# Graph attention with a residual: part of the mask offsets by transfer, and the finish of a block moved from GpSimd to VectorE, ScalarE and a transfer

## The chip, the core and the metric

One core of one Trainium2 chip. The metric is the device time of one execution in microseconds (us), the median of three runs for the kernel before.

## What is computed

x is (8192, 128) in float32, adj (8192, 8192) in int32 with entries 0 and 1. The reference, cut to what matters:

```python
h = relu(layernorm(x))
x_tan = logmap0(h)                              # h scaled per row
wh1, wh2 = x_tan @ a[:D], x_tan @ a[D:]
e = leaky_relu(wh1 + wh2.T, 0.2)                # 8192 x 8192
scores = where(adj > 0, e, -9e15)
x_tan_prime = softmax(scores, axis=1) @ x_tan
out = x + proj(expmap0(x_tan_prime))            # per row: tanh of the norm, and a scale
```

A row without a neighbour gets equal weights, that is the mean over all rows.

## The kernel before

**Tiling.** The 8192 rows of the output are 16 blocks (NB) of 512 rows (four pieces r of 128). For each block the program goes through the 8192 columns in 64 steps (ST) of 128 columns; 16 steps (SQ) are a quarter (NQ = 4 a block). A step holds the scores transposed: 128 columns on the partitions, 512 rows along the free dimension. The step's number over all blocks is g, within its block j.

**One step.** TensorE makes the mask offset in a PSUM bank (mb, five banks): four bf16 products of a 128x128 tile of the mask with diag, the rows' offsets on a diagonal (L858, `mask_step`). In a D step (7 of 16, `D_OF_16`) VectorE then takes max(a8row, nb8) plus that offset into t_sb, a ring of three (L668, `step`), and ScalarE's exp reads t_sb. In the other nine (A steps) ScalarE first writes a relu of the scores into the bank (L408, `score`), the mask products are summed on top of it, and exp reads the bank. Exp (L421, `exp_step`) writes p_sb, a ring of four: exp g waits for product g - 4. Four float32 products of p_sb with v (128 columns of values and one of ones, L872, `product_step`) add up the block's 512 rows in three PSUM banks that rotate (acc).

**Order.** Every engine works its list in the order written. TensorE takes steps in pairs: ahead of the products of g - 1 and g it makes the masks of g + 3 and g + 4; a mask of an A step waits for that step's relu. ScalarE issues the relu of g + 4 behind exp g. VectorE has, between its D steps, the preparation of the block after: row maxima over the masked scores (L603, `row_max`, four a quarter, 128x2048 each), and two pairs of masks a quarter (L614, `make_mask`: the minimum of the entries and 1). Near the end of a block `row_stats` makes the next block's offsets and diag (L640 to L660).

**Entries.** GpSimd issues the loads of adj (L322), cast from int32 to bf16, into adj_sb, which holds four pieces; `make_mask` reads adj_sb and writes the ring s_sb of six quarters (QRING). A load waits until the masks of the pieces before were made. In the first block ScalarE makes the masks (L395).

**The finish of a block** runs during the next one. ScalarE copies the sums out of PSUM behind the exps of j = 2 and 3 (L431); GpSimd adds the mean for rows without neighbours (L331, L334), divides by the sum of weights (L339), squares (L342), takes an inverse root by three Newton steps (L348 to L354), scales (L361) and adds x (L363), with small steps on VectorE between them (L673 to L699) and a tanh on ScalarE (L436). SP loads x and stores the block, each behind the wait for GpSimd's result. The finish of the last block is VectorE's (L757 to L790).

## Time and profile before

| | |
|---|---|
| median of 3 runs | 1298.25 us (1297.0 to 1298.58) |
| the profiled execution, its own time | 1297.11 us |
| its span, first to last instruction | 1295.3 us |
| mean granted TensorE clock | 0.989 of full |
| busy: TensorE, VectorE, ScalarE, GpSimd | 1246.2, 1107.6, 1101.5, 447.1 us |
| moved by DMA | 153.10 MB written, 118 GB/s |

The span is one profiled execution; its own time is 1.8 us longer than the span. Some 100 us are preparation (layer norm, logarithmic map, the first block's masks and maxima), some 10 us at the end are the last block's finish, and what lies between are the 16 blocks. Busy shares are means over these stages; a quarter or a block by itself is cut out by windows of time.

### The profile page before, as it was taken

Reading aid. Unit: us, or ns where it says so; the run is one execution under the profiler, and the core shown is the slowest. Engines: PE = TensorE matmul, PEld = TensorE weight load, DVE = VectorE, ACT = ScalarE, POOL = GpSimd, SP = SyncE. Lnnn points to the kernel's source line nnn. Section 1 sums busy time; section 2 is a strip of 40 time slices with the busy share of each in tenths; the row PEclk is TensorE's granted clock in tenths of the full one; section 3 lists DMA queues with packets and bytes.
Section 4 is the critical chain, followed back from the end, with each engine's and each line's share of the span. In section 5 each row is a group of like instructions: output and inputs, shape, how many; then the busy total and the mean of one; then the engine's idle time right before and its main releaser. Section 6 shows DMA issues by size and latency. Waiting matters only on the chain.

```text
span 1295.3 us, 32147 instructions
## 1 busy us (share of the span) xinstructions
PE 1246.2 (96%) x12689; PEld 1230.8 (95%) x12689; DVE 1107.6 (86%) x1582; ACT 1101.5 (85%) x1802; POOL 447.1 (35%) x570
## 2 busy tenths in 40 slices
PE   6767999999999999999999999999999999999997
PEld 6666999999999999999999999999999999999996
DVE  7698989998999899898989899898989899899323
ACT  7895888888888888888888888888888888888885
POOL 1111124262443424262443335253353325253110
PEclk9978999999999999999999999999999999999999
DMA  9666576666666675667666676676657766672000
GB/s 231 111 139 129 107 133 118 129 119 134 127 122 126 117 151 107 131 121 146 111 123 129 130 135 119 120 135 133 121 110 144 126 128 121 125 136 54 2 17 9
DMA packets 64919, 153.10 MB, mean 118 GB/s; under 512 B 5312, under 2 KB 29952, under 8 KB 64768
## 3 DMA queue, kind: packets, MB, share of 16 engines
q0 software_dynamic: 36864, 134.23, 56.5%
q1 hardware_dynamic: 27904, 16.81, 5.1%
q8 instruction: 99, 1.62, 0.5%
q14 instruction: 52, 0.43, 0.1%
HBM read 281.02 MB, written 4.23 MB: 220 GB/s over the span
## 4 chain that ended last, share of the span: by engine, by line
PE 89%; issue 3%; ACT 3%; DVE 2%; DMA 2%; SPq 0%; POOL 0%; DVEq 0%; ACTq 0%; POOLq 0%
PE acc L872 71%; PE mb L858 17%; ACT s_sb L395 1%; DMA adj_sb<-in_adj_dram 1%; ACT mb L408 1%; DMA v<-in_x_dram 1%; ACT v L458 0%; DVE junk L603 0%; ACT s_sb L466 0%; SPq L237 0%; DVE p_sb L603 0%; DVE v L598 0%; PE acc L812 0%; DVE ob L539 0%; POOL adj_sb L322 0%
## 5 line engine op out<-in xcount | busy, mean ns | idle before, releaser
L872 PE MATMUL acc<-v,p_sb 128*128 128x129 f32 x8192 | 1027.5, 279 | 0.8 <-ACT p_sb L421 0.8
L872 PEld LDWEIGHTS acc<-v,p_sb 128*128 128x128 f32 x8192 | 956.5, 192 | 1.1 <-ACT p_sb L421 1.1
L603 DVE CUSTOM_DVE_ANT_0 junk<-s_sb,brow 128x2048 bf16<-128x2048 bf16 x248 | 574.2, 2315 | 0.0
L668 DVE SCALAR_TENSOR_TENSOR t_sb<-a8row,nb,mb 128x512 f32<-128x512 f32 x448 | 331.9, 741 | 156.0 <-PE mb L858 154.6
L421 ACT ACTIVATE p_sb<-mb,pbias 128x512 f32<-128x512 f32 x576 | 386.5, 678 | 65.0 <-PE acc L872 60.1
L421 ACT ACTIVATE p_sb<-t_sb,bias 128x512 f32<-128x512 f32 x448 | 321.9, 718 | 100.8 <-DVE t_sb L668 82.1
L408 ACT ACTIVATE mb<-a8row,rbias 128x512 f32<-128x512 f32 x576 | 392.0, 681 | 0.0
L322 POOL DMA_DIRECT2D adj_sb<-in_adj_dram x256 | 138.6, 545 | 612.1 <-DVE s_sb L614 556.0
L858 PE MATMUL mb<-diag,s_sb 128*128 128x128 bf16 x4096 | 316.5, 220 | 12.4 <-DVE diag L660 6.8
L858 PEld LDWEIGHTS mb<-diag,s_sb 128*128 128x128 bf16 x4096 | 273.2, 98 | 22.3 <-ACT mb L408 8.0
L614 DVE TENSOR_SCALAR s_sb<-adj_sb 128x4096 bf16<-128x4096 bf16 x120 | 150.9, 1259 | 3.5 <-DMA adj_sb<-in_adj_dram 3.5
L361 POOL TENSOR_TENSOR ob<-vb,fs 128x512 f32<-128x512 f32 x15 | 43.3, 2884 | 103.5 <-DVE fs L699 103.5
L339 POOL TENSOR_TENSOR vb<-acc_sb,fs 128x512 f32<-128x512 f32 x15 | 43.0, 2868 | 19.2 <-DVE fs L673 19.2
L351 POOL TENSOR_TENSOR fs<-fs 128x4 f32<-128x4 f32 x45 | 39.1, 869 | 3.5
L331 POOL TENSOR_TENSOR fm<-musum,flag 128x516 f32<-128x516 f32 x15 | 36.5, 2433 | 0.1
L812 PEld LDWEIGHTS acc<-avec,s_sb 128*128 128x128 f32 x128 | 28.9, 331 | 7.5 <-ACT s_sb L466 7.5
L812 PE MATMUL acc<-avec,s_sb 128*128 128x2 f32 x128 | 28.6, 345 | 5.0 <-ACT s_sb L466 5.0
L395 ACT ACTIVATE s_sb<-adj_sb 128x2048 bf16<-128x2048 bf16 x16 | 30.6, 1915 | 2.0 <-DMA adj_sb<-in_adj_dram 1.9
L363 POOL TENSOR_TENSOR ob<-ob,xb 128x512 f32<-128x512 f32 x15 | 31.2, 2079 | 1.2
L342 POOL TENSOR_TENSOR sq<-vb 128x512 f32<-128x512 f32 x15 | 27.6, 1843 | 1.2
L806 PE MATMUL mb<-ident,v 128*128 128x128 f32 x64 | 17.3, 430 | 10.9 <-ACT v L458 10.9
L334 POOL TENSOR_TENSOR acc_sb<-acc_sb,fm 128x516 f32<-128x516 f32 x15 | 19.3, 1284 | 24.0 <-ACT acc_sb L431 22.9
(122 smaller groups left out, 346.4 us busy)
## 6 DMA issues: line engine op xcount, KB each, us to landing
adj_sb<-in_adj_dram POOLq DMA_DIRECT2D x256, 512.0 KB, 6.9
v<-in_x_dram SPq DMA_DIRECT2D x8, 512.0 KB, 7.3
a8row<-a_rows_dram SPq DMA_DIRECT2D x16, 256.0 KB, 7.0
xb<-in_x_dram SPq DMA_DIRECT2D x16, 256.0 KB, 9.6
out_dram<-ob SPq DMA_DIRECT2D x15, 256.0 KB, 5.7
out_dram<-ob SPq DMA_DIRECT2D x2, 128.0 KB, 1.9
avec<-in_att_dram SPq DMA_DIRECT2D x2, 0.5 KB, 3.5
a_rows_dram<-tr_a SPq DMA_DIRECT2D x1, 32.0 KB, 6.3
```

The lines of the kernel that those rows point to most:

```text
L322: G.dma_start(adj_sb[:, r * QW:(r + 1) * QW], adj[b * BLK + r * P:b * BLK + (r + 1) * P, k * QW:(k + 1) * QW]).then_inc(adj_in[r], 16)
L339: G.tensor_tensor(vb[:, :, :], acc_sb[:, :, 0:D], over_rows(fs[:, 0, :], D), ALU.mult).then_inc(vb_ok, 1)
L361: chain(G.tensor_tensor(ob[:, :, :], vb[:, :, :], over_rows(fs[:, 10, :], D), ALU.mult))
L395: nc.scalar.activation(mask_at(item // R, r), adj_sb[:, r * QW:(r + 1) * QW], ACT.Sign).then_inc(signs_act, 1)
L408: nc.scalar.activation(mb[g % BANKS][:, :], a8row[:, b % 2 * BLK:b % 2 * BLK + BLK], ACT.Relu, bias=rbias[:, j:j + 1]).then_inc(score_ok, 1)
L421: nc.scalar.activation(p_sb[:, g % 4, :], source, ACT.Exp, bias=offset).then_inc(exp_ok, 1)
L603: V.tensor_tensor_reduce(product, mask_at(item // R, r), brow[:, k * QW:(k + 1) * QW], 1.0, -1.0, ALU.mult, ALU.max, pm[:, r, k:k + 1]).th ...
L614: V.tensor_scalar(mask_at(item // R, r, 2), adj_sb[:, r * QW:(r + 2) * QW], 1.0, None, ALU.min).then_inc(signs, 1)
L668: V.scalar_tensor_tensor(t_sb[:, d % 3, :], a8row[:, b % 2 * BLK:b % 2 * BLK + BLK], nb8[:, j:j + 1], mb[g % BANKS][:, :], ALU.max, ALU.ad ...
L812: last = T.matmul(ab_ps[:, t, :], u_t[:, t * P:(t + 1) * P], avec[:, :], start=True, stop=True)
L858: last = T.matmul(mb[g % BANKS][:, r * P:(r + 1) * P], mask_at(g // SQ, r)[:, j % SQ * P:(j % SQ + 1) * P], diag[:, b % 2 * BLK + r * P:b ...
L872: last = T.matmul(acc[:, c:c + DV], p_sb[:, g % 4, r * P:(r + 1) * P], v[:, j, :], start=(j == 0 and r % 2 == 0), stop=True, skip_group_ch ...
```

## The change

Four of the 16 steps of a quarter are now T steps (`T_OF_16`: 5, 8, 11, 13). They have no mask product on TensorE. VectorE multiplies the mask of four column tiles with the rows' offsets, one row to a partition (`scale`, four instructions a quarter, into sc), a DMA transpose on SP's queue turns these 512 KB round (`transpose`, into mt, two buffers), and VectorE's `step` reads the offset from mt instead of PSUM. D steps are two instead of seven (0 and 3), A steps ten instead of nine.

The loads of adj go straight into the ring s_sb, a quarter (four pieces) at a time, and masks are made in place; a load waits until the ring's quarter was used up by TensorE and by `scale`. adj_sb goes.

The finish of a block: VectorE takes the sums out of PSUM together with the mean for rows without neighbours (`fin_sums`, behind its second step); ScalarE squares the undivided sums with a sum along the row (`squares`, ahead of exp j = 9) and later scales them into ob (`scaled_sums`, ahead of exp j = 45); the division goes into the small factors; a transfer of GpSimd's queue adds x into ob in place (`add_x`). Of GpSimd's arithmetic the root is left. VectorE's order within a quarter is new (`dve_block`), and the banks of PSUM go round over the 12 steps that have a mask product. The sum for the mean is taken in acc instead of a mask bank.

The diff, cut ("..." marks what is left out):

```diff
     QRING = 6
-    D_OF_16 = (0, 2, 4, 6, 9, 11, 13)
+    D_OF_16 = (0, 3)
+    T_OF_16 = (5, 8, 11, 13)
+    V_OF_16 = D_OF_16 + T_OF_16
+    TC = len(T_OF_16)
+    MC = (SQ - TC) * P
     BANKS, LEAD, AHEAD = 5, 3, 4
-    SAVE_AT, TANH_AT = (2, 3), 37
+    SQUARES_AT, TANH_AT, SCALED_AT = 9, 39, 45
     CONSTANTS = (0.5, 1.5)
...
+        def tile_of(g):
+
+            k = g % 16
+            if is_t(g):
+                return SQ - TC + T_OF_16.index(k)
+            return k - sum(t < k for t in T_OF_16)
+
...
+            def transpose(q):
+
+                sp.wait_ge(scaled, q + 1)
+                if q >= 2:
+                    sp.wait_ge(t_ok, v_upto((q - 1) * SQ))
+                sp.dma_start_transpose(mt[:, q % 2, :, :], sc[:, :]).then_inc(mt_in[q % 2], 16)
...
+            for b in range(NB):
+                transpose(b * NQ + 1)
+                if 0 < b < NB - 1:
+                    scores(b + 1)
+                transpose(b * NQ + 2)
+                transpose(b * NQ + 3)
+                if b > 0:
+                    store(b - 1)
+                if b + 1 < NB:
+                    transpose(b * NQ + 4)
+                else:
+                    sp.dma_start(xb[:, :, :], rows(x, b)).then_inc(xb_in, 16)
...
+            def load(q):
+
+                if q >= NB * NQ:
+                    return
+                b, k = q // NQ, q % NQ
+                if q >= QRING:
+                    pool.wait_ge(masked, d_upto((q - QRING + 1) * SQ))
+                    pool.wait_ge(summed, a_upto((q - QRING + 1) * SQ))
+                    pool.wait_ge(scaled, q - QRING + 1)
+                for r in range(R):
+                    G.dma_start(mask_at(q, r), adj[b * BLK + r * P:b * BLK + (r + 1) * P, k * QW:(k + 1) * QW]
+                                ).then_inc(adj_in[(q * R + r) % (QRING * R)], 16)
...
+            def add_x(done):
+
+                pool.wait_ge(ob_mul, done)
+                G.dma_start(ob[:, :, :], x[(done - 1) * BLK:done * BLK, :].rearrange("(r p) d -> p r d", p=P),
+                            accum_op=ALU.add).then_inc(ob_ok, 16)
...
-            load(20, 4)
             for b in range(NB):
 
-
-                item = (b + 1) * NQ * R
-                load(item + 8, 2)
                 if b > 0:
-                    empties(b)
-                    weighted(b)
-                load(item + 10, 4)
+                    load(b * NQ + 5)
+                load(b * NQ + 6)
                 if b > 0:
                     root(b)
-                load(item + 14, 4)
+                load(b * NQ + 7)
                 if b > 0:
-                    finish(b)
-                load(item + 18, 6)
+                    add_x(b)
+                load(b * NQ + 8)
 
...
+            def squares(done):
+
+                act.wait_ge(acc_out, 2 * done)
+                for r in range(R):
+                    last = nc.scalar.activation(sq[:, r, :], acc_sb[:, r, 0:D], ACT.Square,
+                                                accum_out=fs[:, 11, r:r + 1])
+                last.then_inc(sq_ok, 1)
+
+            def scaled_sums(done):
+                act.wait_ge(gain_ok, done)
+                if done > 1:
+                    act.wait_ge(out_ok, 16 * (done - 1))
+                for r in range(R):
+                    last = nc.scalar.activation(ob[:, r, :], acc_sb[:, r, 0:D], ACT.Copy, scale=fs[:, 10, r:r + 1])
+                last.then_inc(ob_mul, 1)
...
+                    if b > 0 and j == SQUARES_AT:
+                        squares(b)
                     if b > 0 and j == TANH_AT:
                         tanh(b)
+                    if b > 0 and j == SCALED_AT:
+                        scaled_sums(b)
...
-                    if b > 0 and j in SAVE_AT:
-                        save_acc(b - 1, SAVE_AT.index(j))
...
-                                ).then_inc(signs, 1)
+                wait_entries(dve, item)
+                wait_entries(dve, item + 1)
+                of = mask_at(item // R, item % R, 2)
+                V.tensor_scalar(of, of, 1.0, None, ALU.min).then_inc(signs, 1)
+
+            def scale(q):
+
+                if q >= NB * NQ:
+                    return
+                if q > 0:
+                    dve.wait_ge(mt_in[(q - 1) % 2], 16 * ((q - 1) // 2 + 1))
+                for r in range(R):
+                    last = V.tensor_scalar(sc[:, r * TC * P:(r + 1) * TC * P], mask_at(q, r)[:, MC:QW],
+                                           rs[:, 4, r:r + 1], None, ALU.mult)
+                last.then_inc(scaled, 1)
 
             maxima = [NQ * R]
...
+                scores, t = a8row[:, b % 2 * BLK:b % 2 * BLK + BLK], t_sb[:, n % 3, :]
+                if n >= 3:
+                    dve.wait_ge(exp_ok, v_at(n - 3) + 1)
+                if is_d(g):
+                    dve.wait_ge(masked, d_upto(g) + 1)
+                    offsets = bank(g)[:, :]
+                else:
+                    q, c = g // SQ, T_OF_16.index(g % 16)
+                    dve.wait_ge(mt_in[q % 2], 16 * (q // 2 + 1))
+                    offsets = mt[:, q % 2, :, :].rearrange("p (r c) k -> p r c k", c=TC)[:, :, c, :]
+                    scores, t = scores.rearrange("p (r k) -> p r k", k=P), t.rearrange("p (r k) -> p r k", k=P)
+                V.scalar_tensor_tensor(t, scores, nb8[:, j:j + 1], offsets, ALU.max, ALU.add).then_inc(t_ok, 1)
+
+            x2, y = fs[:, 2, :], fs[:, 4, :]
...
+            def fin_sums(done, pair):
+
+                if pair == 0:
+                    dve.wait_ge(first_ok, done)
+                    if 1 < done < NB:
+                        dve.wait_ge(ob_mul, done - 1)
+                else:
+                    dve.wait_ge(pv_ok, done * ST)
+                for r in (2 * pair, 2 * pair + 1):
+                    c = bank_of(done - 1, pair) + r % 2 * DV
+                    last = V.scalar_tensor_tensor(acc_sb[:, r, :], musum[:, :], flag[:, (done - 1) % 2, r:r + 1],
+                                                  acc[:, c:c + DV], ALU.mult, ALU.add)
+                last.then_inc(acc_out, 1)
...
+            def finish(b, k, slot):
+
+                if (k, slot) == (0, 1):
+                    fin_sums(b, 0)
+                    fin_sums(b, 1)
+                if (k, slot) == (0, 2):
+                    fin_den(b)
+                if (k, slot) in ((1, 0), (1, 1)):
+                    fin_squares(b, slot)
+                if (k, slot) in ((1, 2), (1, 3)):
+                    fin_seed(b, slot - 2)
+                if (k, slot) == (2, 2):
+                    fin_norm(b)
+                if (k, slot) in ((2, 4), (2, 5)):
+                    fin_gain(b, slot - 4)
...
+                        if b > 0:
+                            finish(b, k, slot)
+                        if slot == 0:
+                            if (b, k) != (0, 0):
+                                next_max(item + 1)
+                            else:
+                                make_mask(item)
+                        if slot == 1:
+                            make_mask(item + 2)
+                            if b == 0 and k < 2:
+                                next_max(NQ * R + k)
+                        if slot == 2:
+                            next_max(item + 2)
+                        if slot == 3:
+                            next_max(item + 3)
+                        if slot == 4 and k < NQ - 1:
+                            scale(b * NQ + k + 1)
+                            make_mask(item + 4)
+                        if slot == 4 and k == NQ - 1:
+                            if b + 1 < NB:
+                                row_stats(b + 1, 0)
+                                row_stats(b + 1, 1)
+                            make_mask(item + 4)
+                            if b + 1 < NB:
+                                row_stats(b + 1, 2)
+                                row_stats(b + 1, 3)
+                            scale(b * NQ + k + 1)
+                        if slot == 5:
+                            next_max(item + 4)
 
...
-                b, j = g // ST, g % ST
...
+                if is_t(g):
+                    return
```

## Rows read from the trace of the kernel before

**Rows 1.** Page, busy us, share of the span and instructions of each engine:

```profile
PE 1246.2 (96%) x12689; PEld 1230.8 (95%) x12689; DVE 1107.6 (86%) x1582; ACT 1101.5 (85%) x1802; POOL 447.1 (35%) x570
```

**Rows 2.** Windows: the four quarters of one block; busy us, (records), clock, DMA share, GB/s:

```profile
core 0: us, PE busy (x) PEld busy (x) DVE busy (x) ACT busy (x) POOL busy (x), PEclk, DMA share, GB/s
700.20:718.60 18.40, 18.40 (x194) 18.30 (x193) 16.64 (x21) 16.04 (x28) 10.59 (x8) 1.00 0.68 125
...
sum 73.50, PE 73.39 PEld 72.81 DVE 66.52 ACT 63.89 POOL 29.65; mean PE 18.35 PEld 18.20 DVE 16.63 ACT 15.97 POOL 7.41
```

**Rows 3.** Timeline, TensorE near the end: start us, busy us, engine, line, what, xcount:

```profile
1276.19 0.61 PE L858 MATMUL mb<-diag,s_sb 128*128 128x128 bf16 x8
...
1278.48 0.61 PE L858 MATMUL mb<-diag,s_sb 128*128 128x128 bf16 x8
...
1278.93 2.00 PE L872 MATMUL acc<-v,p_sb 128*128 128x129 f32 x16
...
1280.77 0.39 PE L858 MATMUL mb<-diag,s_sb 128*128 128x128 bf16 x4
```

**Rows 4.** Timeline of ScalarE:

```profile
722.08 0.72 ACT L421 ACTIVATE p_sb<-t_sb,bias 128x512 f32<-128x512 f32 x1 [1.03 <-DVE t_sb L668]
722.71 0.67 ACT L408 ACTIVATE mb<-a8row,rbias 128x512 f32<-128x512 f32 x1
723.32 1.24 ACT L421 ACTIVATE p_sb<-mb,pbias 128x512 f32<-128x512 f32 x2
724.46 0.69 ACT L408 ACTIVATE mb<-a8row,rbias 128x512 f32<-128x512 f32 x1
```

**Rows 5.** Timeline of VectorE, third and fourth quarter of the same block:

```profile
747.52 2.70 DVE L603 CUSTOM_DVE_ANT_0 junk<-s_sb,brow 128x2048 bf16<-128x2048 bf16 x1
...
753.69 1.21 DVE L614 TENSOR_SCALAR s_sb<-adj_sb 128x4096 bf16<-128x4096 bf16 x1
754.83 0.73 DVE L668 SCALAR_TENSOR_TENSOR t_sb<-a8row,nb,mb 128x512 f32<-128x512 f32 x1
755.48 2.28 DVE L603 CUSTOM_DVE_ANT_0 junk<-s_sb,brow 128x2048 bf16<-128x2048 bf16 x1
...
757.69 0.73 DVE L668 SCALAR_TENSOR_TENSOR t_sb<-a8row,nb,mb 128x512 f32<-128x512 f32 x1
```

**Rows 6.** Groups by line and form: shapes xcount, busy us, mean ns, idle before:

```profile
L614 DVE TENSOR_SCALAR s_sb<-adj_sb 128x4096 bf16<-128x4096 bf16 x120 | 150.9, 1259 | 3.5 <-DMA adj_sb<-in_adj_dram 3.5
...
L490 ACT ACTIVATE v<-v,st 128x128 f32<-128x128 f32 x52 | 15.3, 440 | 0.0
...
L660 DVE TENSOR_SCALAR diag<-identb,rs 128x128 bf16<-128x128 bf16 x64 | 11.8, 247 | 0.0
...
L787 DVE SCALAR_TENSOR_TENSOR ob<-vb,fs,xb 128x128 f32<-128x128 f32 x4 | 1.1, 348 | 0.0
L763 DVE SCALAR_TENSOR_TENSOR acc_sb<-musum,flag,acc 128x129 f32<-128x129 f32 x4 | 1.1, 342 | 5.7 <-PE acc L872 5.7
```

**Rows 7.** Transfers by line: xcount, KB each, median us from issue to landing:

```profile
adj_sb<-in_adj_dram POOLq DMA_DIRECT2D x256, 512.0 KB, 6.9
...
xb<-in_x_dram SPq DMA_DIRECT2D x16, 256.0 KB, 9.6
out_dram<-ob SPq DMA_DIRECT2D x15, 256.0 KB, 5.7
```

**Rows 8.** Page, DMA queues: packets, MB, share of 16 engines:

```profile
q0 software_dynamic: 36864, 134.23, 56.5%
q1 hardware_dynamic: 27904, 16.81, 5.1%
```

**Rows 9.** Timeline around the first steps:

```profile
101.59 2.36 DVE L614 TENSOR_SCALAR s_sb<-adj_sb 128x4096 bf16<-128x4096 bf16 x2
...
111.14 1.23 DVE L614 TENSOR_SCALAR s_sb<-adj_sb 128x4096 bf16<-128x4096 bf16 x1 [3.46 <-DMA adj_sb<-in_adj_dram]
...
114.41 0.40 PE L858 MATMUL mb<-diag,s_sb 128*128 128x128 bf16 x4 [3.15 <-ACT mb L408]
```

More of the change, by code:

```diff
@@ L131, in gat_kernel @@
         a_in = sem("a_in")
-        adj_in = [sem(f"adj_in{r}") for r in range(R)]
+        adj_in = [sem(f"adj_in{i}") for i in range(QRING * R)]
+        scaled = sem("scaled")
+        mt_in = [sem(f"mt_in{i}") for i in range(2)]
         consts = sem("consts")
@@ L681, in fin_seed, with fin_squares @@
+            def fin_den(done):
+                dve.wait_ge(acc_out, 2 * done)
+                counted(V.reciprocal(fs[:, 0, :], acc_sb[:, :, D]))
+            def fin_squares(done, stage):
+                if stage == 0:
+                    dve.wait_ge(sq_ok, done)
+                after(links[0])
+                counted(V.tensor_tensor(fs[:, 11, :], fs[:, 11, :], fs[:, 0, :], ALU.mult))
             def fin_seed(done, stage):
@@ new lines, in dve_block @@
+                    item = (b + 1) * (NQ * R) + R * k
+                    for slot in range(len(V_OF_16)):
+                        step(b * ST + k * SQ + V_OF_16[slot])
+                        if b > 0:
[3 more added lines that the diff above has]
+                                next_max(item + 1)
+                            else:
+                                make_mask(item)
[21 more added lines that the diff above has]
+                            next_max(item + 4)
@@ L746, in _ @@
                 row_stats(0, stage)
-            for item in (NQ * R, NQ * R + 2):
-                make_mask(item)
+            scale(0)
             dve.wait_ge(mu_ok, 1)
```

268 lines of the change are left out of this document (96 added, 172 removed).

## Prediction

> **What bounds the kernel now.** I read the shares of the page first: TensorE is busy 96% of the span, VectorE 86%, ScalarE 85% [rows 1]. Shares mix the 100 us of preparation with the main loop, so next I cut one block of 64 steps out in quarters of 16 steps: of 73.50 us TensorE is busy 73.39, VectorE 66.52, ScalarE 63.89, and in its first quarter the granted clock is 1.00 and the DMA engines' share 0.68 [rows 2]. So the main loop is TensorE's alone. Its timeline gives the beat: a pair of steps takes 2.29 us (1276.19 to 1278.48), eight mask products are 0.61 and four 0.39, so the mask part of a step is worth 0.22 us [rows 3]. Sixteen such blocks make almost all of the span.
>
> **TensorE's part.** Four of 16 steps (the T steps 5, 8, 11, 13) lose their mask products: 256 of 1024 steps x 0.22 = 56.3 us less. No pair of steps loses both, so the switch between products and masks stays. A quarter falls from 18.30 (eight pairs of 2.29) to 17.42. That is the gain; the rest asks what of it the other engines let through.
>
> **ScalarE.** From start to next start an exp of a T or D step takes 0.63, a relu 0.61, an exp from PSUM 0.57 [rows 4]. Before: 9 x 1.18 + 7 x 0.63 = 15.0 a quarter. After, ten steps need relu and exp: 10 x 1.18 + 6 x 0.63 = 15.6 of 17.42, and a block gains four Square and four scaled Copy. A Copy of 128x128 with a scale per row is the form of L490: 15.3 us for 52, 0.294 each [rows 6], so 1.18 for four. Square with a sum is in no row: at least 0.294; at most a Copy's whole 0.44 and as much as half of that again for the sum, 0.63; I take 0.4, nearest to the Copy, 1.6 for four (1.2 to 2.5).
> These two bursts meet a short lead. On TensorE the masks of j+3 and j+4 stand ahead of products j-1 and j; relu j+4 is issued behind exp j; exp j waits for product j-4, as p_sb has four places. Burst one stands ahead of exp 9 and holds back mask 14, with everything queued behind it on TensorE: from product 4's end to mask 14 TensorE needs two pairs, 2.29 + 2.07 = 4.36, less 0.16 by which ends lie behind (16 products are busy 2.00, the next mask starts after 1.84 [rows 3]). In these 4.2 ScalarE has exp 8 (0.63), relu 12 (0.61), exp 9 and 10 (1.14), relu 14 to its end (0.7), 3.1 in all: 1.1 to spare, less 0.6 by which it comes late (VectorE's sums, below, push t of step 5 by 0.5). The 1.6 then stop TensorE for 1.1 us. Burst two stands ahead of exp 45, mod 16 step 13: by the same count from product 9 to mask 18, 3.2 are there and 2.5 are needed, 0.7 to spare and 0.2 of idle time ahead; 1.18 - 0.9 = 0.3 us. Over 15 blocks 16.5 + 4.5 = 21 us (0 if there is more lead than I count, 39 if a Square is 0.63 and nothing is hidden of it beyond the above). The removed saves of the accumulators (two a block) lie where ScalarE isn't late, and I count nothing for them.
>
> **VectorE.** From start to next start: a step 0.66, a mask pair 1.14, a row maximum 2.21 [rows 5]. A T step reads t's offsets from SBUF instead of PSUM: with 128 elements that form is 348 ns from SBUF and 342 from PSUM [rows 6], so the price stays. New is the scaling, four bf16 instructions of 512 elements: L660 is 0.184 us a piece at 128 elements, and L614 against L660 gives (1259 - 247)/3968 = 0.255 ns an element [rows 6], so 0.28 each, 1.13 a quarter. A quarter: 6 x 0.66 + 4 x 2.21 + 2 x 1.14 + 1.13 = 16.2 of 17.42. The first quarter of a block also takes the sums out of PSUM (four of L763, 1.1) and the reciprocal, 17.4; the last has row statistics and diag, some 1.1, 17.3. So in two of four quarters VectorE is as long as TensorE, and what is slow there is late at once. By these intervals a block of before is 65.2 (28 steps, 16 maxima, 8 mask pairs, 2.2 of small ones) against 66.5 measured [rows 2], from cases like the maximum of 2.70 [rows 5]; a quarter of this 1.3 I charge to TensorE, 0.33 a block, 5 us. The new wait at the first quarter's second step (first_ok, product of the block before) holds the mask and T step 5 behind it; ScalarE waits for that, and it is the 0.5 above. If the scaling ran at four times 0.255 ns it would be 2.7 a quarter, VectorE 17.8 to 18.9 a quarter, and nothing would be left of the gain; L614 has the same form and speaks against it.
>
> **The transfers.** A transpose of 512 KB a quarter is in no row. From the end of the scaling to the T step that reads it VectorE has a mask pair, three steps, two maxima and a mask pair, 8.7, and 1.2 idle: a latency up to 9.9 us is hidden. Nearest rows: 6.9 us for the 512 KB of adj, 5.7 for a 256 KB store, 9.6 for 256 KB of x [rows 7], which twice over is 19.2. I take 7, the row of the same bytes, and also because the loads of adj are asked for when a quarter's masks are used up, some 4 us ahead of its end, and the scaling ends 8 us ahead (9.9 before a step that comes 2.2 into the next). Engine time: at the rate of the SP queue, 16.81 MB in 5.1% of the span [rows 8], 512 KB take 2.1 us; with 0.68 x 18.4 = 12.5 [rows 2] there are 14.6 of 17.42.
> The Trainium skill prices it twice. DMA: Bandwidth & Descriptors (Latency and other measured facts) gives a DMA transpose 261 GB/s, by which an estimated 2.0 us would leave the sum as it is. VectorE: DVE Perf Modes (The three transpose paths) gives 1309 ns for one 128x128 block in bf16; sixteen in turn would be an estimated 21 us, and the time would be that of the first rival or worse. No run here shows either yet.
> On GpSimd the long operations go; nothing waited for them on the path. The accumulating transfer takes their place, issued ahead of a load (second rival). Behind SP's wait for it stands the last transpose of the block, asked for some 10 us later; free if it lands in those.
>
> **Start and tail.** Ahead of step 0 two mask pairs (2.36) are replaced by the scaling (1.13); the wait of 3.46 for adj, behind which TensorE stood 3.15 [rows 9], falls away, as entries land in the ring directly and early. 1.2 + 3.15, less 0.4 for the first transpose: 4 us (0 to 5). The tail swaps one 512-element operation for three small ones, nothing.
>
> **The sum.** 1295.3 - 56.3 - 4 + 21 + 5 = 1261.0 of span. The profiled execution took 1297.11, 1.8 more than its span, and 1.1 less than the median of the runs: 1261 + 1.8 + 1.1 = 1264 us.
>
> **Rivals.** First, the transposes land late, and it ends slower. Place: VectorE's wait at T step 5, every quarter, with the maxima and masks queued behind it. From that step to the end of the scaling VectorE has 3 x 0.66 + 2 x 2.21 + 1.13 = 7.5; a quarter is then 7.5 + latency. It decides from 9.9, and from 10.8 a quarter is longer than the 18.3 of before. At 12: 64 x (19.5 - 17.42) = 133 more, less the 26 of stalls that it would hide, 1371 us; at the far end of 19.2, 26.7 a quarter and some 1830 (0.02 of its chance). For it: 9.6 for half the bytes. Against: the loads leave a pause just then.
> Second, the entries of adj land late once a block. The load whose first rows are masked in the last quarter is issued behind the accumulating transfer, on the same queue; from ScalarE's burst (13 us into the third quarter) to the mask (9 us into the fourth) there are 13.4 us. The transfer needs 1 to 9.6 (its 256 KB at the SP queue's rate, or the whole landing of x), the first piece of adj behind it 56.5% x 1295.3 / 256 = 2.9 [rows 8], the second lands 6.9 after its turn [rows 7]: 10.8 to 19.4, about even. Late by 2 us: 15 x 2 = 30 us, 1294.
> Third, the bursts are hidden by more lead than I count, and VectorE has no slow cases: 1264 - 21 - 5 = 1238.
>
> **How the numbers follow.** My forecast 0.62 (1250 to 1285 by the ends of Square and of the start); first rival 0.12; second 0.14; third 0.12. The range leaves out most of the first rival and a little of the ends: 1238 to 1306. What a measurement can tell from no change is 0.2%, 2.6 us. Slower: the first rival, and 0.03 of the second when it is late by more than 2.5 us: 0.15. Same: 0.05 between. Faster: 0.80.
>
> **What would show it.** Mask products 3072 instead of 4096, TensorE's quarter 17.4 where nothing waits; once a block about 1.1 us of TensorE waiting for a relu ahead of the 15th step's mask, and a shorter one in the third quarter; VectorE busy about 68 of 71 a block; SP's transposes landing in under 9.9. Wrong would be waits of VectorE's steps or masks for a DMA of over a microsecond in each quarter, scalings of over 0.4 us, or VectorE without idle time.

## The result and the profile after

The changed kernel takes 1252.95 us, median of 4 runs (1252.35 to 1254.88); the kernel before, beside it, 1298.23 (1297.0 to 1298.58). The ratio is 0.9656, with 0.9644 to 0.9667 as its 95% interval, and the difference of the medians is 45.3 us. 1264 had been predicted, 1238 to 1306 as the range. The profiled execution has a span of 1251.2 us, and its clock is 0.989, as before. The ratios given for later kernels, and their intervals, leave out executions over 1.5% above that kernel's fastest, but medians and ranges count all of them, since transposes that land late make such executions too.

Three parts of the page of the changed kernel: busy time, DMA queues, and transfers by line (xcount, KB each, median us from issue to landing).

```profile
PE 1193.6 (95%) x11669; PEld 1172.8 (94%) x11669; DVE 1128.3 (90%) x1866; ACT 1147.1 (92%) x2016; POOL 320.1 (26%) x495
...
q0 software_dynamic: 44784, 138.17, 59.1%
q1 hardware_dynamic: 153104, 46.44, 21.2%
...
s_sb<-in_adj_dram POOLq DMA_DIRECT2D x256, 512.0 KB, 9.8
...
ob<-in_x_dram POOLq DMA_DIRECT2D x15, 256.0 KB, 5.0
...
mt<-sc SPq DMA_TRANSPOSE x64, 5.3
```

Against [rows 1], TensorE has 1020 records fewer (1024 mask products are gone) and 53 us less to do, ScalarE 46 us more, GpSimd 127 less. TensorE is still the busiest. The queue that carries the transposes went from 5.1% to 21.2% [rows 8], and a load of adj now lands in 9.8 us instead of 6.9 [rows 7]. Part of that is that four pieces are now asked for at once instead of two: by the trace the first of four lands in 6.6 us and the last in 12.7 (medians), and before they took 5.1 to 7.9. But the first piece alone is 1.5 us slower than the fastest one of before, so the transfers have become more crowded too.

The windows of one block, quarter by quarter, answer [rows 2] (us, busy us of each engine with its records, granted clock, DMA share, GB/s; TensorE's products and its weight loads, PEld, stand apart).

```profile
676.30:694.00 17.70, 17.27 (x175) 16.98 (x173) 17.07 (x25) 16.77 (x35) 2.12 (x4) 1.00 0.88 169
694.00:711.70 17.70, 17.70 (x181) 17.60 (x180) 16.73 (x23) 16.63 (x27) 11.89 (x16) 1.00 0.65 114
711.70:729.50 17.80, 17.59 (x178) 17.32 (x178) 16.57 (x25) 17.32 (x32) 5.03 (x8) 1.00 1.09 187
729.50:747.20 17.70, 17.56 (x180) 17.28 (x179) 17.46 (x33) 16.11 (x27) 2.13 (x4) 1.00 0.97 169
sum 70.90, PE 70.13 PEld 69.18 DVE 67.83 ACT 66.82 POOL 21.17; mean PE 17.53 PEld 17.30 DVE 16.96 ACT 16.70 POOL 5.29
```

A block takes 70.9 us instead of 73.5. In the second quarter TensorE is never idle; in the others it is, by 0.43, 0.21 and 0.14 us of matmul time. The places are found in TensorE's timeline, where a number in brackets is the idle time ahead of the record and what ended it. First a pair of steps, which answers [rows 3], then the idle stretches of one block's length in the weight loads (the stretch at a block's end comes again at 743.10, with the same 0.31).

```profile
692.27 0.61 PE L941 MATMUL mb<-diag,s_sb 128*128 128x128 bf16 x8
...
694.55 0.39 PE L941 MATMUL mb<-diag,s_sb 128*128 128x128 bf16 x4
...
696.62 0.39 PE L941 MATMUL mb<-diag,s_sb 128*128 128x128 bf16 x4
...
698.68 0.61 PE L941 MATMUL mb<-diag,s_sb 128*128 128x128 bf16 x8
...
672.16 0.23 PEld L941 LDWEIGHTS mb<-diag,s_sb 128*128 128x128 bf16 x4 [0.31 <-ACT mb L429]
...
685.61 0.23 PEld L941 LDWEIGHTS mb<-diag,s_sb 128*128 128x128 bf16 x4 [0.61 <-ACT mb L429]
...
725.38 0.23 PEld L941 LDWEIGHTS mb<-diag,s_sb 128*128 128x128 bf16 x4 [0.38 <-ACT mb L429]
```

A pair with two masks takes 2.28 us (692.27 to 694.55), one with a single mask 2.07 and 2.06: 17.40 a quarter of four and four, 69.6 a block. The three idle stretches are 0.31 + 0.61 + 0.38 = 1.30, and 69.6 + 1.30 is the measured 70.9. (In most other blocks the third one is 0.33 or 0.34.) Each ends with a relu of ScalarE; what held that relu back is seen in ScalarE's timeline.

```profile
681.96 0.68 ACT L429 ACTIVATE mb<-a8row,rbias 128x512 f32<-128x512 f32 x1
682.57 0.30 ACT L448 ACTIVATE sq<-acc_sb 128x128 f32<-128x128 f32 x1
682.77 0.19 ACT L448 ACTIVATION_READ_ACCUMULATOR sq<-acc_sb 128x1 f32 x1
682.86 0.30 ACT L448 ACTIVATE sq<-acc_sb 128x128 f32<-128x128 f32 x1
...
683.74 1.24 ACT L442 ACTIVATE p_sb<-mb,pbias 128x512 f32<-128x512 f32 x2
...
721.68 1.28 ACT L457 ACTIVATE ob<-acc_sb,fs 128x128 f32<-128x128 f32 x4
722.86 0.71 ACT L442 ACTIVATE p_sb<-t_sb,bias 128x512 f32<-128x512 f32 x1
```

Four squares stand between 682.57 and 683.74, 1.17 us: from start to start a Square takes 0.29, because reading its sum (0.19) runs beside the next one. The four scaled copies take 1.18 (721.68 to 722.86). The first burst is the stop of 0.61, the second that of 0.38, and the 0.31 lies behind VectorE's row statistics and scaling at the end of a block.

The scaling in VectorE's timeline, and then its groups by line and form (xcount, busy us, mean ns, idle before), which answer [rows 6].

```profile
701.19 1.13 DVE L650 TENSOR_SCALAR sc<-s_sb,rs 128x512 bf16<-128x512 bf16 x4
```

```profile
L713 DVE SCALAR_TENSOR_TENSOR t_sb<-a8row,nb,mt 128x512 f32<-128x512 f32 x256 | 190.7, 746 | 1.4 <-ACT p_sb L442 1.4
L641 DVE TENSOR_SCALAR s_sb<-s_sb 128x4096 bf16<-128x4096 bf16 x120 | 146.4, 1220 | 0.9 <-DMA s_sb<-in_adj_dram 0.9
L713 DVE SCALAR_TENSOR_TENSOR t_sb<-a8row,nb,mb 128x512 f32<-128x512 f32 x128 | 95.4, 745 | 80.7 <-PE mb L941 79.8
```

A T step costs what a D step does (746 and 745 ns). Its whole idle time is 1.4 us in two waits, which the profile puts down to ScalarE. One of them was for a transposed tile all the same:

```profile
322.81 0.75 DVE L713 SCALAR_TENSOR_TENSOR t_sb<-a8row,nb,mt 128x512 f32<-128x512 f32 x1 [0.20 <-ACT p_sb L442]
```

The exp that it also had to wait for was over at 321.6, and the transpose landed at 322.7, 8.8 us after its issue. So at a block's end the changed kernel has nothing to spare when a transpose is as late as that; the block took 71.4 us. At the D steps VectorE waits 79.8 us for TensorE.

### The profile page after: what moved, and what is told of

Its sections match the earlier page's. It is cut to its first block, busy times and chain, and to the rows that moved or that the text cites. A ratio compares the mean times of both kernels' runs of the same rounds, so it can differ in the third digit from the quotient of the medians.

```text
span 1251.2 us, 30616 instructions
## 1 busy us (share of the span) xinstructions
PE 1193.6 (95%) x11669; PEld 1172.8 (94%) x11669; DVE 1128.3 (90%) x1866; ACT 1147.1 (92%) x2016; POOL 320.1 (26%) x495
## 3 DMA queue, kind: packets, MB, share of 16 engines
q1 hardware_dynamic: 153104, 46.44, 21.2%
## 4 chain that ended last, share of the span: by engine, by line
PE 56%; ACT 15%; DVE 14%; issue 10%; DMA 3%; POOL 1%; SPq 0%; ACTq 0%; DVEq 0%; POOLq 0%
PE acc L956 47%; PE mb L941 9%; ACT mb L429 6%; DVE junk L631 5%; ACT p_sb L442 4%; DVE s_sb L641 3%; DVE t_sb L713 2%; ACT s_sb L417 1%; ACT sq L448 1%; DMA s_sb<-in_adj_dram 1%; DVE sc L650 1%; ACT ob L457 1%; DVE diag L697 1%; DMA mt<-sc 1%; DMA v<-in_x_dram 1%
## 5 line engine op out<-in xcount | busy, mean ns | idle before, releaser
L442 ACT ACTIVATE p_sb<-mb,pbias 128x512 f32<-128x512 f32 x640 | 430.8, 676 | 22.9 <-PE acc L956 17.6
L429 ACT ACTIVATE mb<-a8row,rbias 128x512 f32<-128x512 f32 x640 | 434.3, 679 | 0.0
L442 ACT ACTIVATE p_sb<-t_sb,bias 128x512 f32<-128x512 f32 x384 | 275.8, 718 | 54.1 <-DVE t_sb L713 33.1
L367 POOL DMA_DIRECT2D s_sb<-in_adj_dram x256 | 153.8, 702 | 524.8 <-PE mb L941 493.7
L941 PE MATMUL mb<-diag,s_sb 128*128 128x128 bf16 x3072 | 262.2, 220 | 23.1 <-ACT mb L429 12.0
L941 PEld LDWEIGHTS mb<-diag,s_sb 128*128 128x128 bf16 x3072 | 214.5, 98 | 38.8 <-ACT mb L429 22.9
L713 DVE SCALAR_TENSOR_TENSOR t_sb<-a8row,nb,mt 128x512 f32<-128x512 f32 x256 | 190.7, 746 | 1.4 <-ACT p_sb L442 1.4
L713 DVE SCALAR_TENSOR_TENSOR t_sb<-a8row,nb,mb 128x512 f32<-128x512 f32 x128 | 95.4, 745 | 80.7 <-PE mb L941 79.8
L641 DVE TENSOR_SCALAR s_sb<-s_sb 128x4096 bf16<-128x4096 bf16 x120 | 146.4, 1220 | 0.9 <-DMA s_sb<-in_adj_dram 0.9
L650 DVE TENSOR_SCALAR sc<-s_sb,rs 128x512 bf16<-128x512 bf16 x256 | 72.6, 347 | 0.0
```

What stands on the lines that cost most here:

```text
L367: G.dma_start(mask_at(q, r), adj[b * BLK + r * P:b * BLK + (r + 1) * P, k * QW:(k + 1) * QW]).then_inc(adj_in[(q * R + r) % (QRING * R)], 16)
L429: nc.scalar.activation(bank(g)[:, :], a8row[:, b % 2 * BLK:b % 2 * BLK + BLK], ACT.Relu, bias=rbias[:, j:j + 1]).then_inc(score_ok, 1)
L442: nc.scalar.activation(p_sb[:, g % 4, :], source, ACT.Exp, bias=offset).then_inc(exp_ok, 1)
L641: V.tensor_scalar(of, of, 1.0, None, ALU.min).then_inc(signs, 1)
L650: last = V.tensor_scalar(sc[:, r * TC * P:(r + 1) * TC * P], mask_at(q, r)[:, MC:QW], rs[:, 4, r:r + 1], None, ALU.mult)
L713: V.scalar_tensor_tensor(t, scores, nb8[:, j:j + 1], offsets, ALU.max, ALU.add).then_inc(t_ok, 1)
```

## Experiments

All are edits of the changed kernel. The first three ask what the bursts of ScalarE cost.

**A second set of squares.** Four more Squares, into tiles that nobody reads, behind the four.

```diff
+                for r in range(R):
+                    last = nc.scalar.activation(sq2[:, r, :], acc_sb[:, r, 0:D], ACT.Square,
+                                                accum_out=dum[:, r:r + 1])
```

> Four more squares of the same form stand directly behind the first four, into a buffer that nothing reads: the burst is 2.34 us instead of 1.17. Theory (the lead is used up by the first four): all of the added 1.17 us lands on TensorE, 15 x 1.17 = 17.5 us more, 1270 us, and the gap in the trace grows from 0.61 to about 1.8. Rival (the lead is longer than counted and the 0.61 has another cause): under half of it, 1253 to 1262 us.

1271.45 us (1269.12 to 1279.84), ratio 0.9814 (0.978 to 0.9848): 18.5 us for 60 squares, 0.31 each. Its timeline has one stop of 1.78 us where the changed kernel has 0.61, which is 4 x 0.29 more. So the burst sits at the edge already: nothing of a further Square is hidden.

```profile
693.80 0.23 PEld L946 LDWEIGHTS mb<-diag,s_sb 128*128 128x128 bf16 x4 [1.78 <-ACT mb L431]
```

**Squares one by one**, ahead of exps 7, 9, 11 and 13.

```diff
-    SQUARES_AT, TANH_AT, SCALED_AT = 9, 39, 45
+    SQUARES_AT, TANH_AT, SCALED_AT = (7, 9, 11, 13), 39, 45
```

> The four squares of a block no longer stand together ahead of exp 9 but one each ahead of exps 7, 9, 11 and 13; nothing else is changed. Theory (the burst overruns ScalarE's short lead: TensorE's pair behind exp 10 takes 2.67 us instead of 2.06 in the trace of the changed kernel, 0.61 a block): one square of 0.29 us fits the spare time of a pair, the 0.61 goes, 15 x 0.6 = 9 us less, 1244 us. Rival (ScalarE's total load sets the pace, 15.6 us of work and the finish in 17.4 a quarter, and where the squares stand does not matter): no change, 1253 us.

1257.5 us, but the four runs reach from 1246.69 to 1269.53 (ratio 0.9657, 0.9609 to 0.9706). The fastest is near the theory, the others are 1 to 17 us slower than the changed kernel, and neither forecast says why; its trace is read below.

**Three T steps.** Step 13 becomes a D step again.

```diff
-    D_OF_16 = (0, 3)
-    T_OF_16 = (5, 8, 11, 13)
+    D_OF_16 = (0, 3, 13)
+    T_OF_16 = (5, 8, 11)
```

> Three T steps in a quarter instead of four: step 13 is a D step again, with its mask product on TensorE; VectorE's, ScalarE's and GpSimd's lists stay, the scaling and the transpose are a quarter smaller. Theory (TensorE sets the pace and a step's mask product is worth 0.224 us): 64 x 0.224 = 14.3 us more, 1267 us. Rival (VectorE or ScalarE sets the pace by now): no change, or less than half of that, 1253 to 1260 us.

1256.52 us (1256.49 to 1258.12), ratio 0.968 (0.9666 to 0.9695): 3.6 us more, a quarter of the 14.3 that 64 mask parts of 0.224 are. The rival's range holds it. TensorE's idle stretches in one block of it:

```profile
615.71 0.23 PEld L941 LDWEIGHTS mb<-diag,s_sb 128*128 128x128 bf16 x4 [0.37 <-ACT mb L429]
655.82 0.23 PEld L941 LDWEIGHTS mb<-diag,s_sb 128*128 128x128 bf16 x4 [0.27 <-ACT mb L429]
```

That is 0.64 us of idle time instead of 1.30. A block is 69.6 + 0.9 + 0.64 = 71.1 (the transposes of its trace are 71.2 apart, block to block). Most of the work put back on TensorE fills time that it stood idle: of the fourth T step's 0.9 us a block, 0.66 are taken back by ScalarE and VectorE.

**All gaps at once**: the squares one by one; the scaled copies two ahead of exp 45, two ahead of exp 47; the load of adj ahead of the accumulating transfer; the block's last scaling behind VectorE's last step.

```diff
-                if b > 0:
-                    add_x(b)
                 load(b * NQ + 8)
+                if b > 0:
+                    add_x(b)
...
+                        if slot == 5 and k == NQ - 1:
                             scale(b * NQ + k + 1)
```

> All three gaps that the trace of the changed kernel shows in a block are attacked together: the squares one each ahead of exps 7, 9, 11, 13; the scaled copies two ahead of exp 45 and two ahead of exp 47; the scaling of the next block's first mask quarter behind the last V step instead of ahead of it; and the adj load ahead of the accumulating transfer, as that one is asked for later now. Theory (TensorE's gaps of 0.61, 0.38 and 0.31 us a block are these three): 15 x 1.30 = 19.5 us less, 1233 to 1236 us. Rival (ScalarE and VectorE, both over 90% busy, make other gaps instead): at most half of it comes back, 1243 us or more.

1295.08 us, median of 10 runs from 1284.98 to 1317.14: nearly all of the gain of the change is gone (ratio 0.9941, 0.9915 to 0.9967). The trace, of an execution of 1312.96 us, has a wait that the changed kernel does not have. The waits for a transposed tile, of this kernel and then of the one with the squares one by one (us in total, times, longest us):

```profile
DVE t_sb L716 <- DMA mt<-sc: 60.5, 17, 20.0
```

```profile
DVE t_sb L714 <- DMA mt<-sc: 11.2, 2, 10.4
```

This is the first rival of the prediction, late transposes, in neighbours of the kernel for which it was forecast. Not all come late: the long waits are all for the one that is issued at a block's end, and not in each block. In the kernel with the squares one by one it is a single one. SP's transpose, GpSimd's four loads of adj next to it, VectorE's step behind it and TensorE's masks:

```profile
455.67 2.80 SPq L309 DMA_TRANSPOSE mt<-sc  x1
...
456.06 2.12 POOL L367 DMA_DIRECT2D s_sb<-in_adj_dram  x4 [14.49 <-PE mb L942]
...
474.73 0.75 DVE L714 SCALAR_TENSOR_TENSOR t_sb<-a8row,nb,mt 128x512 f32<-128x512 f32 x1 [10.36 <-DMA mt<-sc]
...
476.87 0.61 PE L942 MATMUL mb<-diag,s_sb 128*128 128x128 bf16 x4 [9.34 <-ACT mb L429]
...
478.46 3.70 PE L957 MATMUL acc<-v,p_sb 128*128 128x129 f32 x16
```

The loads start 0.39 us behind the transpose, and the transpose lands after 19.0 us, 10.36 of which VectorE waits. In the changed kernel the same two are 1.3 us apart, and it lands in 5.9:

```profile
456.25 1.99 SPq L309 DMA_TRANSPOSE mt<-sc  x1
...
457.57 2.12 POOL L367 DMA_DIRECT2D s_sb<-in_adj_dram  x4 [14.49 <-PE mb L941]
```

Windows of the two over ten us from there (columns as above), the changed kernel first; then the other, with its second ten and the stretch behind the wait:

```profile
456.00:466.00 10.00, 9.86 (x103) 9.63 (x101) 9.94 (x16) 8.41 (x14) 2.12 (x4) 1.00 0.94 160
```

```profile
455.67:465.67 10.00, 9.11 (x91) 8.71 (x90) 8.63 (x12) 8.06 (x13) 2.12 (x4) 1.00 1.18 81
465.67:475.67 10.00, 1.86 (x17) 1.67 (x15) 0.94 (x3) 0.15 (x1) 0.00 (x0) 0.80 0.86 136
476.90:482.00 5.10, 4.52 (x25) 4.20 (x26) 5.10 (x10) 4.20 (x10) 0.00 (x0) 0.50 0.28 56
```

The packets of the DMA engines take more time than in the changed kernel (1.18 against 0.94; packets that overlap count each, so the share can pass 1) and move half as much (81 against 160 GB/s): single 4 KB packets of the load take up to 4.7 us in this trace, where the changed kernel has 0.32. TensorE then has nothing to do for 9 us, its granted clock falls to 0.50 (1.2 GHz), and the sixteen products of a pair take 3.70 us instead of 2.00 just behind the wait. So one late transpose costs the wait and, as an estimate, some 2.5 us at the low clock (half of the 5 us up to 482).

Why only one block of that kernel comes to this is seen some 30 us ahead of the wait's end, in VectorE's timeline:

```profile
445.51 0.75 DVE L714 SCALAR_TENSOR_TENSOR t_sb<-a8row,nb,mt 128x512 f32<-128x512 f32 x1 [0.83 <-DMA mt<-sc]
```

The transpose before, that of the third quarter, landed in 10.8 us, and VectorE waited 0.83 us for it. So the block's last scaling and its transpose came 0.9 us later against the load, which waits for TensorE: 0.40 instead of 1.32 us. In the traces of the three kernels that have late transposes without being told to wait (this one, all gaps at once, and the late scaling below), the load follows sooner than usual in that kernel, by over 0.2 us, at eight block ends, and six of these stand behind such a wait of 0.2 to 0.8 us.

The next six kernels test this. **A tied start**: SP's last transpose of a block waits for the same two counters as the load, so both start together.

```diff
+                if q > 0 and q % NQ == 0:
+                    sp.wait_ge(masked, d_upto(q * SQ))
+                    sp.wait_ge(summed, a_upto(q * SQ))
                 sp.dma_start_transpose(mt[:, q % 2, :, :], sc[:, :]).then_inc(mt_in[q % 2], 16)
```

> The changed kernel, with one wait more on SyncE: a block's last transpose waits for the same two counters as the load of adj behind it, so both start at once (it starts 1.3 us later, and the load no longer comes 1.3 us after it). Theory (what counts is how close the load starts): this transpose lands in 15 to 28 us instead of 6.1; 9.9 us were hidden, less the 1.3 that it starts later, so VectorE and with it TensorE wait 6 to 19 us a block, 15 times, and some 3 us a block go at the lower granted clock behind the wait: 1370 to 1560 us. Rival (a transpose that is late has another cause): 6.1 + 1.3 = 7.4 us lie within the 9.9, 1252 to 1256 us.

1314.9 us (1306.32 to 1344.27), ratio 1.0109 (1.0059 to 1.0159): the one added wait makes the kernel slower than the one before the change. Less than forecast: the loads came 0.31 to 0.44 us behind (0.73 in one block), most of these transposes landed in about 10 us, and three took over 20. The worst, with its load, and the sum of the waits (the profiled execution is the longest of the four):

```profile
473.01 3.57 SPq L312 DMA_TRANSPOSE mt<-sc  x1
...
473.32 2.13 POOL L370 DMA_DIRECT2D s_sb<-in_adj_dram  x4 [14.87 <-PE mb L944]
...
499.34 0.75 DVE L716 SCALAR_TENSOR_TENSOR t_sb<-a8row,nb,mt 128x512 f32<-128x512 f32 x1 [17.64 <-DMA mt<-sc]
```

```profile
DVE t_sb L716 <- DMA mt<-sc: 76.7, 16, 17.6
```

It landed in 26.2 us, and VectorE waited 17.64 of them: 8.6 are hidden here, as in the case above (19.0 - 10.36).

**The last scaling alone** behind VectorE's last step.

> The changed kernel with one edit: the last scaling of a block stands behind VectorE's last step of the block instead of ahead of it. It frees the step by 1.13 us, so the gap of 0.31 a block in TensorE's last quarter goes: 15 x 0.31 = 4.7 us, 1248. But the transpose then starts 0.7 us later (a step) and the load of adj follows it by 0.6 us instead of 1.3: by the theory of the close start it lands in 8 to 10 us, just hidden, and now and then in 15 or more, each of which costs 10 us or more: 1248 to 1290, with runs over 5 us apart. Rival (a close start costs nothing by itself): 1248, runs within 3 us.

1283.41 us (1273.21 to 1292.77), ratio 0.9862 (0.9802 to 0.9923). An edit that only puts four instructions of 0.28 us behind a step costs 30 us, with runs 20 us apart: in its trace, of the longest of the four, the load follows at 0.66 to 0.96 us in most blocks, and in two at -0.23 and 0.30, where the transpose landed in 18.0 and 23.0 us.

**The load waits for the transpose.** The opposite edit, in four kernels: on the changed kernel, on the late scaling, on the squares one by one, and on all gaps at once. (When the first two were forecast, the times of the last two were known.)

```diff
+                if q > QRING and q % NQ == 1:
+                    t = q - QRING + 1
+                    pool.wait_ge(mt_in[t % 2], 16 * (t // 2 + 1))
```

> The changed kernel with the wait on GpSimd alone. Theory: the transpose at a block's end lands in 4.2 us instead of 6.1 to 8.8; 9.9 are hidden in both cases, and the entries of adj still come in time, so nothing: 1252 to 1254 us. Rival (some of the 1.30 us of TensorE's gaps a block come from that transpose or from adj): more than 3 us either way.

> The last scaling of a block behind VectorE's last step (as in the run before, which took 1283 with runs 20 us apart), and GpSimd's load of adj at a block's end waits for the transpose before it. Theory (the load's close start was the whole price): that transpose lands in 4.2 to 5 us, the gap of 0.31 a block in the last quarter stays away, 1253 - 4.7 = 1248 us, runs within 3 us. Rival (the later scaling itself is the price): 1273 to 1293 still.

> Squares one by one ahead of exps 7, 9, 11 and 13, and GpSimd's load of adj at a block's end waits for the transpose before it. Theory: as the squares alone, without the one transpose of 19 us: 1244 to 1247 us, runs within 3 us of each other. Rival: 1246 to 1270 with runs far apart, as without the wait.

> The kernel with all four gaps of TensorE taken away (squares spread, scaled copies in two halves, the load of adj ahead of the accumulating transfer, the block's last scaling behind the last step), and one wait more on GpSimd: the load of 2 MB of adj that is issued at a block's end waits until the transpose issued just before it has landed. Theory (a transpose crawls when that load starts within 1 us of it: in the kernel without the wait, it landed in 15.6 to 27.8 us where the load came -0.2 to 0.5 us after it, in 6.1 at 1.3 us in the changed kernel): the transpose lands in about 4.2 us, VectorE has no wait for it of over 1 us, the granted clock stays at 1.00 from the first block on, and the time is 1233 to 1240 us, runs within 3 us of each other. Rival (it is not the load; TensorE without gaps is given a lower clock, or the transposes are late by another cause): 1285 to 1317 as without the wait, with the same waits. Price of the wait if the entries of adj then come late: 2.9 us later a block, of which 13.4 - 9.9 = 3.5 are free, so none.

| kernel | without the wait, us | with it, us |
|---|---|---|
| the changed kernel | 1252.95 (1252.35 to 1254.88) | 1253.14 (1252.36 to 1254.78) |
| the last scaling later | 1283.41 (1273.21 to 1292.77) | 1252.03 (1250.57 to 1253.0) |
| squares one by one | 1257.5 (1246.69 to 1269.53) | 1248.3 (1247.92 to 1248.76) |
| all gaps at once | 1295.08 (1284.98 to 1317.14) | 1249.87 (1243.96 to 1255.33) |

The wait itself is free, and it takes 31, 9 and 45 us from the kernels whose transposes came late. In the last of them, a transpose and the load that now waits for it:

```profile
736.73 2.59 SPq L309 DMA_TRANSPOSE mt<-sc  x1
...
741.52 2.15 POOL L370 DMA_DIRECT2D s_sb<-in_adj_dram  x4 [18.38 <-PE mb L948]
```

It landed in 4.2 us. Over the traces of twelve kernels (all but that with three T steps, whose transposes are smaller), the transposes at the ends of blocks, by how long after them the load of adj starts:

| load behind the transpose, us | transposes | landing, us: least, median, most |
|---|---|---|
| -0.2 to 0.32 | 6 | 15.6, 19.6, 26.2 |
| 0.36 to 0.44 | 15 | 8.6, 10.4, 27.8 |
| 0.6 to 1.0 | 22 | 7.8, 8.7, 9.8 |
| 1.2 to 1.7 | 41 | 4.3, 6.1, 8.8 |
| 4.7 or more (held) | 84 | 4.2, 4.3, 5.9 |

The start of the load is not the whole account: 0.44 us gave 9.7 us in one block and 23.2 in another of the same kernel, 0.36 gave 27.8, and 0.41 gave 8.6, outside what the last expectation above says of this range. The DMA packets in the traces order these cases better. A transpose is 2048 packets of 256 bytes there, the load packets of 4 KB, and the landing goes with how many of the 2048 have not started when the load's first packet does:

| packets of the transpose still to start | transposes | landing, us: least, median, most |
|---|---|---|
| 0 (all 84 held, 23 others) | 107 | 4.2, 4.4, 6.5 |
| 4 to 50 | 21 | 4.6, 6.8, 9.1 |
| 55 to 184 | 20 | 7.8, 8.7, 9.8 |
| 252 to 371 | 11 | 9.7, 10.0, 19.6 |
| 820 to 2048 | 9 | 15.6, 21.2, 27.8 |

At 0.36 us there were 1161 left and at 0.41 142; at 0.44 there were 300 in the block of 9.7 us and 973 in that of 23.2.

Three expectations fell short. Squares one by one with the wait came to 1248.3 us, not to 1244 to 1247: the stops of 0.34 and 0.31 stayed, and 0.20 a block is left ahead of another mask. The later scaling with the wait saved 1.1 us, not 4.7: the gap of 0.31 came back as 0.16 to 0.25 ahead of another mask, 0.34 and 0.61 stayed. And all gaps with the wait, for which 1233 to 1240 had been expected, had two runs at 1244 and two at 1255. In its profiled run (1243.96) the third quarter's transpose, which runs beside the last rows of one load, the next load and the accumulating transfer, landed in 9.2 us or more in eight blocks, 11.2 at most, VectorE waited 3.3 us for it, and TensorE's waits for a relu still add up to 12.4 us (22.9 in the changed kernel). What the runs of 1255 waited for was not seen.

**Two tries at the best order.** Squares one by one, the wait, and the scaled copies in halves, with the accumulating transfer ahead of the load as in the changed kernel: first at exps 45 and 47 with the later scaling, then at 45 and 46 without.

```diff
-    SQUARES_AT, TANH_AT, SCALED_AT = 9, 39, 45
+    SQUARES_AT, TANH_AT, SCALED_AT = (7, 9, 11, 13), 39, (45, 47)
```

> Squares one by one, scaled copies two ahead of exp 45 and two ahead of exp 47, the block's last scaling behind the last step, and the wait of GpSimd's load of adj for the transpose before it; the accumulating transfer stays ahead of the next load, as in the changed kernel. Theory: from the 1248.3 of squares and wait, less the two gaps of 0.34 and 0.31 that are left a block: 1248.3 - 15 x 0.65 = 1238.5 us (1236 to 1242), all runs within 3 us, since the order that let the third quarter's transpose land in 9.2 to 11.2 us is not taken over. Rival (that transpose lands late in this one too): 1244 to 1255 with runs 10 us apart, as with the load ahead of the accumulating transfer.

1258.69 us (1254.94 to 1260.08), ratio 0.969 (0.9673 to 0.9707), and a third reason: the entries of adj. GpSimd's load and VectorE's mask, and the sum of the waits:

```profile
731.33 3.74 POOL L370 DMA_DIRECT2D s_sb<-in_adj_dram  x4
...
742.54 1.23 DVE L647 TENSOR_SCALAR s_sb<-s_sb 128x4096 bf16<-128x4096 bf16 x1 [1.19 <-DMA s_sb<-in_adj_dram]
```

```profile
DVE s_sb L647 <- DMA s_sb<-in_adj_dram: 15.9, 16, 1.8
```

This is the second rival, and its 15.9 us are most of the 20 between forecast and time. The copies end later, so the accumulating transfer and the load behind it come 2.4 us later after the quarter's transpose, and the entries 1.19 us too late: 1.2 to 1.4 us are all the room that the changed kernel has there.

> Squares one by one, scaled copies two ahead of exp 45 and two ahead of exp 46 (not 47), and the wait of GpSimd's load of adj for the transpose before it; the block's last scaling stays where the changed kernel has it. With the copies at exps 45 and 47 the accumulating transfer, and the load queued behind it, came 2.4 us later, and VectorE's mask waited 1.2 us a block for adj: of those 2.4 some 1.2 to 1.4 are free. Theory: with exp 46 they come about 1.2 us later, adj is just in time, VectorE waits for it under 0.3 us a block, and of the squares-and-wait kernel's 1248.3 the gap of 0.34 a block goes: 1243 us. Rival (less than 1.2 is free, or the copies at 46 stop TensorE as at 45): VectorE's waits for adj of 0.3 to 1 us a block, 1248 to 1258.

1249.1 us (1247.74 to 1250.63), ratio 0.9623 (0.9607 to 0.9639). The load is 1.2 to 1.3 us later and VectorE's waits for adj fall to 2.0 us in all, so the room is as reckoned; but TensorE's stop of 0.34 is still there, since two and two copies around one exp are a burst as well. The rival's second half held. The fastest kernel of steady time is thus the squares one by one with the wait, 1248.3 us, ratio 0.9618 (0.9602 to 0.9634); from this last kernel it can't be told apart.

## Why the prediction was right, point by point

**TensorE's part** held: 3072 mask products, a quarter of 17.40 (17.42 forecast). A block is 16 x 0.224 = 3.6 us shorter by it.

**The Square was mis-sized.** It was taken at 0.4 us, four at 1.6, and it takes 0.29, four at 1.17; the stop is 0.61 instead of 1.1, and 15 x 0.49 = 7.3 us of the 11 between forecast and time. The mechanism is the forecast one (a burst of four against a short lead; the doubled squares cost their whole price). The lower bound, 0.294, was the better choice: the sum along the row costs a read of 0.19 that the next Square hides. The scaled copies stop TensorE for 0.33 to 0.38 (0.3 forecast), VectorE at the block's end for 0.31 (0.33). Two figures of the upper end do not come out as worked: 0.44 and half of it again are 0.66, not 0.63, and with 0.63 the two bursts are 15 x (2.5 - 0.5) + 4.5 = 34.5 us, not 39.

**A term was missing.** In the block of before that [rows 2] cut into quarters, TensorE's weight loads already had one stop:

```profile
723.43 0.23 PEld L858 LDWEIGHTS mb<-diag,s_sb 128*128 128x128 bf16 x4 [0.28 <-ACT mb L408]
```

It stands behind an exp that waited 1.03 us for VectorE's D step [rows 4]. It is gone, which was not in the sum: 0.28 a block, some 4 us. So a block: 3.6 + 0.3 - 1.3 = 2.6 us, which is 73.5 - 70.9. The Square's 7.3 and these 4 are the two large terms of the 11 us. Beside them stand terms of about 1 us that nearly cancel: for the gain 1.0 more in the masks, and the 1.1 by which the median was put above the profiled execution and was not; against it up to 1.2 in the scaled copies, 1.3 in the first block, and 1.3 in two blocks that took 71.4 and 71.6. That a stop of before would go was luck: nothing in the sum asked for it.

**The start** was put at 4 us. The products of steps 5 and 6 come 4.3 us earlier; by the end of the first block TensorE is 6.2 ahead (a group of 20 loads at 185.64 before, at 179.41 after), the two more being the first block's shorter work, of which the masks alone had promised 3.6.

**VectorE** held: 1.13 us for the scaling (1.13), the T step at the price of a D step, 67.83 of 70.9 us busy (68 of 71).

**The transposes** were forecast to land in 7 us and be hidden up to 9.9; the median is 5.3, the longest 9.8, and one step waited, for 0.20. Their share of the queue, (21.2% x 1251.2 - 5.1% x 1295.3)/64, is at least 3.1 us of all engines each, not 2.1 (the loads of x had left that queue). The shortest landing here is 4.2 us. The Trainium skill, DMA: Bandwidth & Descriptors (Latency and other measured facts), by whose 261 GB/s an estimated 2.0 us would do, is nearer than VectorE: DVE Perf Modes (The three transpose paths), whose 1309 ns a block, sixteen in turn, would make an estimated 21 us.
What failed is the argument against the first rival. It was that the loads leave a pause just then, put at some 4 us. The pause is 3.4 and 4.2 us behind two of a block's four transposes and 8.0 behind a third, but 1.3 at a block's end, where the scaling comes later, behind the row statistics, and 0.5 is too little. Nor are 9.9 us hidden there: the mask pair that the count has first stands ahead of the scaling, the sums taken out of PSUM (1.1) come in, and nearly all of the idle 1.2 is gone, which leaves 8.6. The longest landing there is 8.8. The kernel has its gain by that margin, which the prediction did not work out for a block's end, so there it was right by luck; and the squares one by one, the later scaling and all gaps at once, each meant to improve the kernel, used the margin up. The chance of 0.12 was for a latency that is always long; the latency that depends on a neighbour's start was not thought of.
The Trainium skill, DMA: Bandwidth & Descriptors (Rules for kernel authors), says that a transpose next to ordinary DMAs needs nothing; that stands in a rule on transposes that corrupt each other's output, and it does not speak of time. In time such a neighbour has a price here: 4.2 us with the load held, 15.6 to 26.2 with the load within 0.32 us.

**The second rival** was called about even in its sum, given 0.14, and did not come: the waits of VectorE for adj are 0.9 us in all. But it was close, as the 1.2 to 1.4 us of room show. **The third**, hidden bursts, did not come either: 1.30 us of stops are left a block.

## What to carry to other kernels

When transfers fill the DMA engines, an edit on a compute engine moves the starts of transfers against each other, and that can outweigh what the edit saves: list for each transfer that someone waits for what else starts before it has landed, and hold back the one that can wait. Here one wait on a queue that had time cost nothing and was worth 9 to 45 us in the neighbours.
A median landing says little where someone waits for the longest; read the least and the most of each place in the loop.
Taking work off the bounding engine pays only while the engines beside it have room: of the fourth T step's 0.9 us a block three quarters came back as stops.

## What the runs showed of the hardware

A DMA transpose of 512 KB within SBUF landed in 4.2 us when no load started within 4.7 us behind it, and in up to 27.8 when 2 MB of converting loads on GpSimd's queue started within 0.44 us. In the first ten us of one that landed in 19.0 the DMA engines' share was 1.18 at 81 GB/s. How late it gets goes with how many of its 2048 packets have not started when the load's first one does: 6.5 us at most with none left, 15.6 to 27.8 with 820 or more. Which resource the two then share, no run here tells: neither the size of the load nor that of its packets was varied.

The granted clock of TensorE fell to 0.50 in a wait of 9 us and was back at 1.00 some 5 us after its work began again, which by an estimate adds about 2.5 us to such a wait.

A Square with a sum along 128 elements shows as 0.30 us and a read of 0.19, and four of them take 1.17 us.
